# Score slots, exponentials, shifts and the phase boundary of a cross-attention kernel, rearranged

**Trace summary.** The page is one execution under the profiler, slowest core; times in us unless marked ns, Lnnn a source line. Parts: engine busy times, 40 slices in busy tenths (PEclk is TensorE's granted clock), DMA queues, the critical chain, the costliest instruction groups (busy, mean ns, idle before and its releaser), DMA issues. The chain is left out here.

```text
span 1720.8 us, 30932 instructions
## 1 busy us (share of the span) xinstructions
PE 1666.1 (97%) x11016; PEld 849.4 (49%) x11016; DVE 1157.7 (67%) x2367; ACT 945.8 (55%) x1422; POOL 419.4 (24%) x519
## 2 busy tenths in 40 slices
PE   4989999999999999999998899999999999999997
PEld 4445556465464554645543344444444444444443
DVE  7665555665556655556456787778778877888774
ACT  7755555555545555455545465655565555555552
POOL 0000000000000000000000555555555555555556
PEclk8999999999999999999998999999999999999999
DMA  7455354452644527355236445655565556555621
GB/s 233 147 204 173 117 214 157 166 189 90 239 140 173 197 74 256 118 181 193 89 147 232 186 181 228 245 220 198 217 243 189 190 206 244 220 216 198 244 105 67
DMA packets 81620, 315.17 MB, mean 183 GB/s; under 512 B 5408, under 2 KB 9760, under 8 KB 71840
## 3 DMA queue, kind: packets, MB, share of 16 engines
q1 hardware_dynamic: 81568, 314.47, 49.7%
HBM read 184.43 MB, written 130.02 MB: 183 GB/s over the span
## 5 line engine op out<-in xcount | busy, mean ns | idle before, releaser
L75 PE MATMUL ps_s<-x_hi,g_hi 128*128 128x512 f16 x1024 | 389.0, 380 | 8.4 <-ACT s L520 8.4
L84 PE MATMUL ps_o<-u,p_hi 128*128 128x512 f16 x1024 | 388.9, 380 | 0.0
L77 PE MATMUL ps_s<-x_hi,g_lo 128*128 128x512 f16 x1024 | 388.9, 380 | 0.0
L76 PE MATMUL ps_s<-x_lo,g_hi 128*128 128x512 f16 x1024 | 388.8, 380 | 0.0
L85 PE MATMUL ps_o<-u,p_hi 128*128 128x512 f16 x1024 | 388.6, 379 | 0.0
L86 PE MATMUL ps_o<-u,p_lo 128*128 128x512 f16 x1024 | 388.6, 379 | 0.0
L520 ACT ACTIVATE s<-ps_s,c_bias 128x512 f32<-128x512 f32 x256 | 176.0, 688 | 306.5 <-PE ps_s L77 303.4
L654 DVE TENSOR_TENSOR score_max<-score_max,tile_max 128x1 f32<-128x1 f32 x257 | 40.8, 159 | 315.6 <-ACT s L520 313.8
L973 ACT ACTIVATE p_hi<-ps_bc 128x512 f16<-128x512 f32 x256 | 149.4, 593 | 168.8 <-DVE ps_bc L1089 167.2
L725 POOL PARTITION_ALL_REDUCE key_max<-early_max x1 | 0.7, 711 | 891.8 <-DVE early_max L663 891.8
L1214 POOL TENSOR_TENSOR y<-y,gamma_b 128x512 f32<-128x512 f32 x128 | 162.8, 1272 | 196.5 <-ACT y L983 196.5
(11 more groups left out here) (100 smaller groups left out, 2373.4 us busy)
## 6 DMA issues: line engine op xcount, KB each, us to landing
scores<-s SPq DMA_DIRECT2D x30, 2048.0 KB, 7.6
s<-scores SPq DMA_DIRECT2D x30, 2048.0 KB, 7.9
x<-xT_in SPq DMA_DIRECT2D x32, 1024.0 KB, 9.3
u_halves<-u_out SPq DMA_DIRECT2D x64, 512.0 KB, 3.1
u<-u_halves SPq DMA_DIRECT2D x16, 2048.0 KB, 11.6
y<-x_in SPq DMA_DIRECT2D x32, 1024.0 KB, 10.0
out<-y SPq DMA_DIRECT2D x31, 1024.0 KB, 5.6
mask<-maskT_in SPq DMA_DIRECT2D x32, 256.0 KB, 10.2
```

What stands on the lines that cost most here:

```text
L75: pe.matmul(out, lhs_hi, rhs_hi, start=first, stop=False)
L76: pe.matmul(out, lhs_hi, rhs_lo, start=False, stop=False)
L77: return pe.matmul(out, lhs_lo, rhs_hi, start=False, stop=last)
L84: pe.matmul(out, lhs_hi, rhs_hi, start=False, stop=False, skip_group_check=True)
```

**Timings so far.**

| what | us |
| --- | --- |
| median of 3 runs (lowest to highest) | 1722.55 (1722.43 to 1723.09) |
| the profiled execution: time, span | 1722.6, 1720.8 |
| PE busy, whole span | 1666.1 (97%) |
| DVE, ACT, POOL busy, whole span | 1157.7 (67%), 945.8 (55%), 419.4 (24%) |
| PE busy in 965 to 1015 us | 43.21 of 50 |
| PE busy in 1115 to 1700 us | 585.00 of 585 |
| granted PE clock in 1115 to 1700 us | 1.00 |
| granted PE clock in 910 to 915, 915 to 920, 920 to 925 us | 0.71, 0.84, 0.50 |

**Reference program.**

```python
qh = (q @ Wq + bq).reshape(Bn, Tq, H, DK)
kh = (k @ Wk + bk).reshape(Bn, Tk, H, DK)
vh = (v @ Wv + bv).reshape(Bn, Tk, H, DK)
attn = jnp.einsum('bqhd,bkhd->hbqk', qh, kh)
attn = attn * mask[None]
attn = attn - jnp.max(attn)
attn = jnp.exp(attn) * mask[None]
attn = attn / (jnp.sum(attn, axis=-1, keepdims=True) + 1e-15)
out = jnp.einsum('hbqk,bkhd->bqhd', attn, vh).reshape(Bn, Tq, H * DK)
out = out @ Wo + bo
x = out + residual
mu = jnp.mean(x, axis=-1, keepdims=True)
var = jnp.mean((x - mu) ** 2, axis=-1, keepdims=True)
return (x - mu) / jnp.sqrt(var + 1e-05) * gamma + beta
```

**Change tried.**

- Four score slots in place of two (`s_more` is new), each with its own semaphore; scores are loaded four units ahead, and those of units 2 and 3 at the start of the phase.
- `exps` runs for unit n + 3 instead of n + 2 behind unit n; before the first group ACT does the exponentials of unit 2, and its first steps stand in another order.
- The places of `spread` and `sums` in the first three units are new, and DVE's order in the first two is now that of the rest.
- `shift` (minus mean times 1/std) is made by POOL instead of DVE.
- TensorE does 10 matmuls at the end of the first phase and 12 more `write_once` behind `sums(0)` whose results nobody reads.
- In the last unit DVE applies mean, gamma, 1/std and beta in two instructions a tile; ACT's normalization and POOL's two multiplies and adds are left out there, and the last stores wait for DVE.

```diff
+WARM = 6
...
             group(NG - 1, False, True)
+
+            pe.wait_ge(f_lo_done, NG * FT + GBANKS)
+            for i in range(10):
+                pe.matmul(ps_f[i % GBANKS][:, :], x_hi[:, 0, 0, 0:P], x_hi[:, 0, 0, :], start=True, stop=True)
...
+        s_more = sb("s_more", [P, 2, NP, TT])
...
+        less_mean, minus_one = sb("less_mean", [P, TB]), sb("minus_one", [P, 1])
...
-        s_in = [sem(f"s_in{i}") for i in range(2)]
+        s_in = [sem(f"s_in{i}") for i in range(UNITS)]
...
         def spread_at(first, u):
-            if first and u < 2:
-                return ({19: 0, 21: 1, 23: 2, 25: 3, 27: 4, 29: 5, 31: 6}, {14: 0, 16: 1, 18: 2, 20: 3, 23: 4, 25: 5, 28: 6, 31: 7})[u]
+            if first and u < 3:
+                return ({17: 0, 19: 1, 21: 2, 23: 3, 25: 4, 27: 5, 30: 6},
+                        {12: 0, 14: 1, 16: 2, 18: 3, 21: 4, 23: 5, 26: 6, 29: 7},
+                        {4: 0, 7: 1, 10: 2, 13: 3, 16: 4, 19: 5, 22: 6, 25: 7})[u]
             return {2: 0, 5: 1, 8: 2, 11: 3, 14: 4, 17: 5, 20: 6, 23: 7}
 
         def sums_at(first, u):
-            return (30, 24)[u] if first and u < 2 else 15
+            return (20, 15, 17)[u] if first and u < 3 else 15
+
+        def scores_of(u):
+
+            return (s32 if u % UNITS < 2 else s_more)[:, u % 2, :, :]
...
             def load_scores(n, u):
-                sp.wait_ge(p_scaled, (n - 1) * NP)
-                sp.dma_start(s32[:, u % 2, :, :].rearrange("r p t -> r (p t)"),
+                if not isinstance(n, int) or n >= UNITS:
+                    sp.wait_ge(p_scaled, (n - UNITS + 1) * NP)
+                sp.dma_start(scores_of(u).rearrange("r p t -> r (p t)"),
                              scores_d[bass.ds(n - UB, 1), :, :].rearrange("a p n -> p (a n)"))\
-                  .then_inc(s_in[u % 2], 16)
+                  .then_inc(s_in[u % UNITS], 16)
...
             load_u(0, B - 1)
+            load_scores(2, 2)
             for to, of in ((gamma_b, gamma), (beta_b, beta)):
                 load_row(to, of).then_inc(affine_in, 16)
             load_x(0, 0)
+            load_scores(3, 3)
             load_x(0, 1)
...
                 for u in range(UNITS):
+                    if not last:
+                        load_scores((g + 1) * UNITS + u, u)
                     if not (last and u >= UNITS - 2):
-                        load_scores(g * UNITS + u + 2, u)
                         load_x(g, u + 2)
...
-                        sums(n + 2, s)
+                        sums(n + 2, u + 2)
...
-            for o in ps_o[2:4]:
+
+            for o in (*ps_o[2:4], *ps_o[2:4] * WARM):
                 write_once(o)
...
-                act.wait_ge(shift_done, (g * UNITS + u) * TB + t + 1)
+                if isinstance(g, int) and g == NG - 1 and u == UNITS - 1:
+                    return
+                act.wait_ge(shift_done, (g * UNITS + u) * TB + t + 1 + TB)
...
-                    late = first and u == 0
+                    more3 = not (last and u >= UNITS - 3)
                     halves(0, 1)
-                    if more2:
-                        exps(n + 2, u, 0)
+                    if more3:
+                        exps(n + 3, u + 3, 0)
                     halves(2)
-                    if more2:
-                        exps(n + 2, u, 1)
+                    if more3:
+                        exps(n + 3, u + 3, 1)
                     halves(3)
                     if more:
                         fill(n + 1, 0)
                     norm(g, u, 0)
                     halves(4, 5)
-                    if more2 and not late:
+                    if more2:
                         r_first(n + 2)
                     if more:
                         fill(n + 1, 1)
                     norm(g, u, 1)
                     halves(6)
-                    if more2 and not late:
+                    if more2:
                         r_second(n + 2)
...
+                act.wait_ge(o_written, t + 1 if t < 2 else t + 1 + 2 * WARM)
...
             quarter_exps(1)
+            quarter_exps(2)
+            r_first(0)
             act.wait_ge(bo_in, 16)
             first_fill(0)
-            r_first(0)
+            r_second(0)
             first_fill(1)
-            r_second(0)
-            quarter_exps(2)
+            quarter_exps(3)
             round_p(0, 0, 0)
-            quarter_exps(3)
             round_p(0, 0, 1)
             first_fill(2)
             round_p(0, 0, 2)
             first_fill(3)
             for p in range(3, NP):
                 round_p(0, 0, p)
+            exps(2, 2, 0)
             r_first(1)
             r_second(1)
+            exps(2, 2, 1)
...
+                dve.wait_ge(shift_done, k + 1)
...
+                if isinstance(g, int) and g == NG - 1 and u == UNITS - 1:
+                    finish(u, t)
+
+            def finish(u, t):
+
+
+                k = (NU - UNITS + u) * TB + t + 1
+                y = y32[:, u, t, :]
+                if t == 0:
+                    dve.wait_ge(affine_in, 32)
+                dve.wait_ge(mean_done, k)
+                dve.scalar_tensor_tensor(y, y, mean_var[:, t, 0:1], gamma_b[:, :], ALU.subtract, ALU.mult)\
+                   .then_inc(last_centered, 1)
                 dve.wait_ge(rstd_done, k)
-                dve.tensor_scalar(shift[:, t:t + 1], mean_var[:, t, 0:1], rstd[:, t:t + 1], -1.0, ALU.mult, ALU.mult)\
-                   .then_inc(shift_done, 1)
+                dve.wait_ge(last_centered, t + 1)
+                dve.scalar_tensor_tensor(y, y, rstd[:, t:t + 1], beta_b[:, :], ALU.mult, ALU.add)\
+                   .then_inc(last_shifted, 1)
...
-                    invert_at, second_at = ((6, None), (5, 6))[u] if first and u < 2 else (3, 5)
+                    invert_at, second_at = 3, 5
...
                     residual(g, u, 2)
                     if more2:
-                        if second_at is None:
-                            second_part(n + 1)
-                            split(7)
-                            third_part(n + 1, 1 - s)
-                        else:
-                            third_part(n + 1, 1 - s)
-                            split(7)
-                    else:
-                        split(7)
-                    shift_of(g, u, 2)
+                        third_part(n + 1, 1 - s)
+                    split(7)
                     residual(g, u, 3)
-                    shift_of(g, u, 3)
...
+                pool.tensor_tensor(less_mean[:, t:t + 1], mean_var[:, t, 0:1], minus_one[:, :], ALU.mult)
                 pool.wait_ge(eps_added, k)
                 pool.tensor_tensor(rstd[:, t:t + 1], var_eps[:, t:t + 1], minus_half[:, :], ALU.pow)\
                     .then_inc(rstd_done, 1)
+                pool.wait_ge(rstd_done, k)
+                pool.tensor_tensor(shift[:, t:t + 1], less_mean[:, t:t + 1], rstd[:, t:t + 1], ALU.mult)\
+                    .then_inc(shift_done, 1)
...
-            def group(g):
+            def group(g, last):
                 for u in range(UNITS):
                     for t in range(TB):
                         inv_std(g, u, t)
-                        affine(g, u, t)
-
-            with pool.Fori(0, NG) as g:
-                group(g)
+                        if not (last and u == UNITS - 1):
+                            affine(g, u, t)
+
+            with pool.Fori(0, NG - 1) as g:
+                group(g, False)
+            group(NG - 1, True)
```

More of the change, by code:

```diff
@@ L778, in output_phase @@
         normed, scaled, shifted, bo_filled = sem("normed"), sem("scaled"), sem("shifted"), sem("bo_filled")
+        last_centered, last_shifted = sem("last_centered"), sem("last_shifted")
         y_stored = [sem(f"y_stored{i}") for i in range(UNITS)]
@@ L858, in _ @@
             for t in range(TB):
-                sp.wait_ge(shifted, NU * TB - TB + t + 1)
+                sp.wait_ge(last_shifted, t + 1)
                 sp.dma_start(tokens(out, B - 1, UNITS - 1)[:, t, :], y32[:, UNITS - 1, t, :])\
@@ L868, in _, with sums @@
             pe.sem_inc(o_summed, 2 * TB)
-            def sums(n, s):
+            def sums(n, u):
                 if not (isinstance(n, int) and n == 0):
@@ L880, in sums @@
                         mm = pe.matmul(ps_sum[32 * q:32 * q + 32, 0:HT], sel_sum[:, i, :],
-                                       s32[:, s, p, th * HT:(th + 1) * HT],
+                                       scores_of(u)[:, p, th * HT:(th + 1) * HT],
                                        start=(i == 0), stop=(i == 3), skip_group_check=True)
@@ L956, in exps @@
                 if not isinstance(n, int) or n >= UB:
-                    act.wait_ge(s_in[u % 2], 8 * n - 8 * (u % 2))
-                e = s32[:, u % 2, :, :].rearrange("r (a b) t -> r a b t", a=2)[:, :, 2 * half:2 * half + 2, :]
+                    act.wait_ge(s_in[u % UNITS], 4 * n - 4 * (u % UNITS) + (16 if u % UNITS >= UB else 0))
+                e = scores_of(u).rearrange("r (a b) t -> r a b t", a=2)[:, :, 2 * half:2 * half + 2, :]
```

(31 more changed lines are left out.)

**Forecast.** TensorE was taken to bound both phases, leaving only its waits and low clock to save: 3.5 us at the boundary, 7.4 in the first units, 2.5 at the end, together 13.4, so 1709 us (1705.5 to 1714 in 8 of 10 cases).

**Outcome.** The edit hardly moved the run time (-0.44%).

The changed kernel takes 1715.25 us (median of 6 runs, 1714.99 to 1716.67) against 1723.22 us for the kernel before beside it: 8.0 us less, ratio 0.9956, interval 0.9943 to 0.9968. The profiled execution has a span of 1713.4 us.

The account below looks back on a forecast made before the run.

Parts of the forecast that it names:

- The direction: Whole kernel: faster by over 0.2%, chance 0.94; within 0.2% 0.03, slower 0.03.
- the boundary: Between the two phases: idle-time matmuls hold TensorE's clock, so both sums and the six spreads run faster; about 3.5 us saved.
- the end: Behind the last product: DVE's two operations replace a shift, a normalization and two POOL operations; 2.5 us saved.
- the untouched steady units: Second phase after its start: TensorE busy in all of 1115 to 1700 us, so these units stay as they are.
- the first units: Start of the second phase: earlier sums of unit 3 and POOL's shift remove TensorE's waits and low clock; 7.4 us net.
- the 0.3 forecast: Last ten matmuls of the first phase: 2.2 us in a pause of 2.4, perhaps 0.3 us too long.
- 8.4 us back, less about 1 us of new small waits: Second phase's first units: old waits and low clock go, unit 1's earlier spread adds small waits; 7.4 us net.
- the extra POOL step: Last unit: an added POOL operation, a cost subtracted to reach 2.5 us; its own size was not stated.
- hides behind POOL's 1/std: Last unit: DVE's first operation runs beside POOL's 1/std, leaving only the second on the path, 0.7 us.
- The way to a slower end: Every steady unit: longer POOL path or tighter order makes DVE hold up a spread, 0.6 us in 28 units, about 1726 us.

**Why the prediction was wrong.**

The forecast was 1709 us, from three savings on TensorE's path: 3.5 us at the phase boundary, 7.4 in the first units of the second phase, 2.5 at the end. The time came to 1715.25 us. The direction, the boundary, the end and the untouched steady units were right; the first units failed.

**The main cause.** The kernel got 8.0 us faster because three stretches became shorter: 3.7 us between the last score product and the first output product (16.95 to 13.23), where TensorE keeps its clock and ACT's new order avoids a wait; 2.5 us behind the last product (9.28 to 6.81), where DVE replaces one ACT and two POOL operations; and only 2.05 us in the 785 us between. It missed the forecast there mainly because the rewritten unit 0 made a new wait at the start of unit 1. DVE, ACT and PE in the changed kernel, where the columns are start, us, engine, line, operation, and in brackets idle before and releaser:

```profile
940.65 0.70 DVE L1108 TENSOR_TENSOR ps_bc<-s,ps_bc 128x512 f32<-128x512 f32 x1 [2.20 <-PE ps_bc L910]
...
946.26 1.76 DVE L1091 RECIPROCAL ps_sum<-den 128x256 f32<-128x256 f32 x1
...
947.93 0.67 DVE L1124 SCALAR_TENSOR_TENSOR y<-ps_o,y 128x512 f32<-128x512 f32 x1
...
949.52 0.67 DVE L1108 TENSOR_TENSOR ps_bc<-s,ps_bc 128x512 f32<-128x512 f32 x1
...
950.22 0.60 ACT L992 ACTIVATE p_hi<-ps_bc 128x512 f16<-128x512 f32 x1 [3.77 <-DVE ps_bc L1108]
...
950.98 0.61 ACT L997 ACTIVATE ps_o<-bo_b 128x512 f32<-128x512 f32 x1
...
951.64 0.39 PE L85 MATMUL ps_o<-u,p_hi 128*128 128x512 f16 x1 [2.39 <-ACT ps_o L997]
...
953.28 0.63 PE L87 MATMUL ps_o<-u,p_lo 128*128 128x512 f16 x1
```

The sum of unit 2 stands between two spreads, so DVE stands 2.20 us; then DVE makes the reciprocal (1.76 us) before the residual of token tile 1, though that tile had long been summed; and ACT rounds a tile that waits for DVE before it refills that tile's output bank. Unit 1 alternates between banks 0 and 1 from its second product on, so TensorE stood 2.39 us for the bank, and then ran at half clock (products 0.43 us apart) for about 3.4 us. The kernel before had no wait for an output bank. With the residual and the refill put first the kernel took 1712.26 us, and first to last output product fell from 783.72 to 780.61 us; with the sum moved behind DVE's fifth spread it took 1712.56 us and 780.48. The changed kernel without its 22 matmuls whose results nobody reads had the same 2.39 us wait but kept its clock, and took 782.23 us: of the 3.1 us some 1.5 are the clock. These 3.1 us are over half of the 5.35 by which the stretch fell short of its 7.4; the rest is in other waits, below.

**Steady units bound by TensorE.** Right: busy for all of 1115 to 1695 us.

**The boundary.** The 3.5 us were put down to the clock alone. The size was right (3.7), the reason two thirds: with those 22 matmuls alone on the kernel before, the stretch shrank by 2.6 us, and the second sum then waited 1.08 us for an exponential, a wait that half clock had hidden. In the changed kernel, where ACT makes that exponential earlier, this wait is gone and the stretch 1.1 us shorter. The forecast gave ACT's order no part, so that its size came true is in part luck. Nor is the clock's part fixed: in the changed kernel without the 22 matmuls the first sum still took 1.93 us, and only the spreads and the second sum ran at half clock. The ten matmuls at the phase's end ran past the pause by 0.2 us, near the 0.3 forecast.

**The first units.** The step that failed is "8.4 us back, less about 1 us of new small waits". The old waits of 7.0 us and their low clock, 8.4 us together, did go. In their place came waits of 4.4 us (2.39 for the bank, 0.31 for unit 1's reciprocals, 0.91 and 0.76 for split tiles) and 1.7 us lost to half clock: 6.1 us, not 1; the difference of 2.3 is, but for 0.3, the 2.05 that the stretch shows. Even with the residual and the refill first, the stretch saved 5.2 us and not 7.4, since waits of 2.95 us were left (0.31, 0.97, 0.91 and 0.76). The prediction followed the reciprocals to the next spread, found room there, and never followed DVE's order on to the other thing TensorE needs, an output bank that DVE has read and ACT has refilled. With the old places kept and the rest of the change in, the kernel took 1716.80 us and the stretch 785.37: the new places are worth 1.65 us there, of which 1.0 us is waits and the rest the length of half clock, which differs between executions.

**The end.** Right in size: 2.5 us. The four operations taken off the path (the shift, ACT's normalization, POOL's two) come to 3.5 us; less 0.7 for DVE's second operation, and less what the forecast took for the extra POOL step, by its sum some 0.3, that made the 2.5. The 0.3 was too dear for that step: with the DVE end alone on the kernel before, without the step, the end took 6.67 us against 6.81, so it costs 0.14. But there POOL's 1/std took 0.87 us beside DVE's first operation and not 0.55, so that "hides behind POOL's 1/std" was not free of cost, and the two errors pull against each other: that the size came so near is in part luck.

**The way to a slower end**, a DVE delay in every steady unit, did not happen: TensorE was busy for all of those 580 us.

What stays open: whether the 0.91 and 0.76 us waits can be had back, and how often the clock falls behind a wait of 2.39 us; one of two profiled executions with that wait showed it.

**What to carry to other kernels.**

When sums or reciprocals are moved ahead to feed one consumer, follow the in-order engine through everything behind them, and ask of each output bank who must read and refill it before the next unit starts; unit boundaries that use two banks at once are where it shows. Matmuls that only keep TensorE busy shortened a stretch with a forced pause by 2.1 to 2.6 us here, though a gain in the whole time is barely shown (ratio 0.9982 to 1.0 on the kernel before); and at full clock the next wait, hidden until then, sets the pace, so the two have to be planned together. Compare stretches of a trace between fixed events, for a program's other phases can scatter by as much as the part under study, and count the waits apart from the half clock: the same instructions took 785.77 and 788.12 us in two executions by the clock alone.

**What the runs showed of the hardware.**

The moment and length of half clock differ between executions of the same instructions. Up to the last unit, the kernel with the DVE end alone is the kernel before; its first sum took 2.80 us and not 3.25, and behind the same 5.67 us wait half clock lasted about 4.6 us in it and 3 us in the other. Behind the bank's wait of 2.39 us one kernel ran at half clock for 3.4 us and another not at all. The Trainium skill, "TensorE: Matmul & The Clock Gate", Part 1, says that the clock is either half or full and that its watch runs freely, not in step with the kernel, so that the point of change depends on where the matmuls fall in it; these traces agree on the two levels and on the varying moment, with 0.43 or 0.22 us from product to product and little between.

A POOL operation on one element a partition took 0.19 us in the steady units and 0.64 us in the last one, where it ran beside DVE's operation on two tensors in SBUF (1708.71 to 1709.48 us) and ended just behind it, at 1709.54. In the kernel with the DVE end alone it was the 1/std beside it that went from 0.55 to 0.87 us. The Trainium skill, "SBUF — State Buffer", section "SBUF: two separate sides", states that DVE with two SBUF inputs and a GpSimd operation that reads SBUF take one port pair in turn, each for a whole instruction. These two cases agree, but not every overlap was slowed. In the changed kernel POOL did one more such small operation just before, 0.05 us behind the start of DVE's:

```profile
1708.71 0.77 DVE L1141 SCALAR_TENSOR_TENSOR y<-y,mean_var,gamma_b 128x512 f32<-128x512 f32 x1
1708.76 0.19 POOL L1224 TENSOR_TENSOR var_eps<-mean_var,ln_eps 128x1 f32<-128x1 f32 x1 [3.63 <-DVE mean_var L1129]
1708.90 0.64 POOL L1226 TENSOR_TENSOR less_mean<-mean_var,minus_one 128x1 f32<-128x1 f32 x1
```

It took its usual 0.19 us, and so did the shift at 1710.11 us beside DVE's second operation (from 1710.07). What lets an operation through so near DVE's start is not shown.
